# Own products of all chunks placed behind or among the last selected ones, with tangent rows taken back from DRAM

## What was changed

The own products no longer stand in round q + 7: chunk 0 stands in round 12, chunks 1 and 2 in 13, chunk 3 in 14, and chunks 4 to 6, 7 and 8, 9 and 10, and 11 in the rounds 15, 16, 17 and 18. The tangent rows of chunks 0 to 8 are stored to DRAM, and each own unit of these chunks loads its two tiles of them into its slot of A, behind the columns of adj. XT is written again once its store three chunks back has landed. The products of chunk 11 run first for all tiles of output half 0, then for half 1, and the first half is taken out of PSUM one count earlier than the second.

```diff
-TAIL_OWN = 14
-OWN_AFTER = {7: 3, 12: 4}
+OWN_PLAN = {12: ((0, 4),), 13: ((1, 1), (2, 2)), 14: ((3, 2),), 15: ((4, 0), (5, 0), (6, 0)), 16: ((7, 0), (8, 0)),
+    17: ((9, 0), (10, 0)), 18: ((11, 0),)}
+TAIL_WAIT = {15: 6, 16: 6, 17: 0, 18: 0}
+KEPT = 9
+STORE_BEFORE = 12
...
-        q = own_at(c, nch)
-        if q is not None:
-            own = [("own", c, 2 * q + i) for i in (0, 1)]
-            after = OWN_AFTER.get(c, 2)
-            mine = mine[:after] + own + mine[after:]
-        wait = TAIL_OWN if c > 14 else 0
+        for q, after in reversed(OWN_PLAN.get(c, ())):
+            mine[after:after] = [("own", c, 2 * q + i) for i in (0, 1)]
+        wait = TAIL_WAIT.get(c, 0)
...
+                    q = k // 2
+                    if q < KEPT:
+                        sp.wait_ge(S["xt_stored"], 16 * (q + 1))
+                        sp.dma_start(A[:, n % RING, 2 * OWN:2 * OWN + 2 * P],
+                                     xt_dram[q * P:(q + 1) * P, k % 2 * 2 * P:(k % 2 + 1) * 2 * P]).then_inc(S[f"ld{n % RING}"], 16)
+
+            def store_xt(q):
+
+                sp.wait_ge(S["h"], q + 1)
+                wait_n(sp, "xt_stored", 16 * q)
+                sp.dma_start(xt_dram[q * P:(q + 1) * P, :], XT[:, q % 3, :]).then_inc(S["xt_stored"], 16)
...
+                done = rows_at(c - 1)[2] if c > 2 else None
+                if done is not None and done < KEPT and c < 15:
+                    store_xt(done)
                 for n, unit in enumerate(UNITS):
                     if unit[1] == c and unit[0] == "own":
+                        if c == 15 and unit[2] == STORE_BEFORE:
+                            store_xt(KEPT - 1)
                         load_a(n)
...
                     if back >= 3:
-                        dve.wait_ge(S["used"], OWN_DONE[back - 3])
+                        dve.wait_ge(S["xt_stored"], 16 * (back - 2))
...
-                    dve.wait_ge(S["used"], 2 * NT)
+                    dve.wait_ge(S["used"], 2 * NT - 2 + 2 * o)
...
-                    pe.wait_ge(S["h"], q + 1)
+                    if q >= KEPT:
+                        pe.wait_ge(S["h"], q + 1)
                     if q == 0 and t == 0:
-                        pe.wait_ge(S["s1_gated"], GATED[2])
+                        pe.wait_ge(S["s1_gated"], GATED[8])
+                    if q == NCH - 1:
+
+                        if t == 1:
+                            wait_loaded(pe, n + 1)
+                        i, first = t // 2, t % 2 * 2
+                        for tile in (first, first + 1):
+                            at = (2 * n - k % 2 * 2 + tile)
+                            last = p.matmul(PS[:, 2 + i, 0:OW], XT[:, q % 3, blk(tile)], loaded(at)[:, i * OW:(i + 1) * OW],
+                                            start=False, stop=tile == BLK - 1)
+                        last.then_inc(S["used"], 1)
+                        return
+                    rows = A[:, n % RING, 2 * OWN + h * P:2 * OWN + (h + 1) * P] if q < KEPT else XT[:, q % 3, blk(t)]
                     for i in (0, 1):
-                        last = p.matmul(PS[:, 2 + i, 0:OW], XT[:, q % 3, blk(t)], loaded(m)[:, i * OW:(i + 1) * OW],
-                                        start=q == 0 and t == 0, stop=q == NCH - 1 and t == BLK - 1)
+                        last = p.matmul(PS[:, 2 + i, 0:OW], rows, loaded(m)[:, i * OW:(i + 1) * OW],
+                                        start=q == 0 and t == 0, stop=False)
```

More of the change, by code:

```diff
@@ L102, in chunk_at @@
     return c - SHIFT if SHIFT <= c <= nch + SHIFT - 1 else None
-def own_at(c, nch):
-    return chunk_at(c - 3, nch)
 def work(nch):
@@ L159, in build @@
     LAST = {g: max(IN_GROUP[g]) for g in range(len(GROUPS))}
-    OWN_DONE = {t[2] // 2: 2 * n + 2 for n, t in enumerate(UNITS) if t[0] == "own" and t[2] % 2}
     GATED = {f: i + 1 for i, f in enumerate(GATE_ORDER)}
@@ L174, in build, with parts @@
     LOADS = {}
+    def parts(kind, g, k):
+        return BLK // len(GROUPS[g]) if kind == "selected" else 2 if kind == "own" and k // 2 < KEPT else 1
     for n, t in enumerate(UNITS):
         same = [UNITS[i] for i in range(n % RING, n + 1, RING) if (UNITS[i][0] == "selected") == (t[0] == "selected")]
-        LOADS[n] = sum(BLK // len(GROUPS[g]) if kind == "selected" else 1 for kind, g, k in same)
+        LOADS[n] = sum(parts(*unit) for unit in same)
     with ExitStack() as ctx:
@@ L285, in build @@
         xg_dram = nc.dram_tensor("xg_scratch", [1 + N, P], F32).ap()
+        xt_dram = nc.dram_tensor("xt_scratch", [NCH * P, CW], F32).ap()
         x1_dram = nc.dram_tensor("x1_scratch", [NCH * P, CW], F32).ap()
@@ L297, in build @@
                 "hb_sq", "hb_norm", "hb_tanh", "hb_ready", "y2_ready", "rm_psum", "rm_ready", "bias_ready", "resid",
-                "s1_gated", "l0_mm", "tanh", "fused", "mx_read", "v1", "rs1", "nm1", "y1", "v2", "rs2", "nm2", "x1_ready", "x1_stored",
+                "s1_gated", "l0_mm", "tanh", "fused", "mx_read", "v1", "rs1", "nm1", "y1", "v2", "rs2", "nm2", "x1_ready", "x1_stored", "xt_stored",
                 "x1_tr", "x1t", "mx", "sq1", "m2m", "minv", "q", "tq", "n8", "inv8", "tc", "lns", "alphabeta", "scaled",
```

## The program it belongs to

```python
xn = n(x)                                  # with scale and shift
gate = hard choice of (xn @ Wn + bn + gumbel(u))
view2 = (adj * gate[:, None] * gate[None, :]) @ xn
fg = sigmoid([xn, view2] @ Wg + bg)
x1 = n(x + n(fg * (xn @ W1 + b1) + (1 - fg) * (view2 @ W2 + b2) + x))
h = proj(mobius_add(proj(mobius_matvec(weight, x1)), hyp_bias))
xt = logmap0(h)                            # the tangent rows
support = adj @ xt
out = n(x1 + proj(expmap0(relu(logmap0(proj(expmap0(support)))))))
```

## The kernel as it stood

| | before |
|---|---|
| median of 3 runs | 548.0 us (547.64 to 548.96) |
| profiled execution, time | 548.32 us |
| profiled execution, span of the slowest core | 546.6 us (cores 541.0 to 546.6) |
| mean granted TensorE clock of that core | 0.906 |
| busy: TensorE, VectorE, ScalarE, GpSimd | 446.5, 383.9, 300.9, 280.1 us |
| own products (L1319), 192 records | 67.3 us busy, 7% of the chain that ended last |
| low parts of the splits (L1007), 108 records | 131.2 us busy, 8% of that chain |
| DMA | 126.68 MB, mean 232 GB/s |

### Profiler output for the unedited kernel

One profiled execution on the slowest core, in us unless ns is written; L12 is line 12 of the kernel. 1 busy time (PEld: TensorE's weight loads), 2 busy tenths in 40 slices (PEclk: granted clock), 3 DMA queues, 4 the chain that ended last, 5 costly groups with the idle time before them and its releaser, 6 DMA issues.

```text
span 546.6 us, 6431 instructions; the slowest of 8 cores (541.0 to 546.6 us)
## 1 busy us (share of the span) xinstructions
PE 446.5 (82%) x1723; PEld 294.2 (54%) x1723; DVE 383.9 (70%) x1413; ACT 300.9 (55%) x627; POOL 280.1 (51%) x256
## 2 busy tenths in 40 slices
PE   7677999985999489859899988989989779865860
PEld 3565644344787347637566555556665547443530
DVE  4699880154878359697889788589885878677545
ACT  5678530134666234757385657385855565366632
POOL 4312006685874626853854758467865874214202
PEclk9555999997999889998999998999999998967795
DMA  7699699999999987889695969978994854283000
GB/s 215 135 334 346 221 289 295 307 305 326 314 329 267 307 271 219 226 249 267 189 311 169 285 197 311 262 208 246 289 332 120 274 152 176 72 313 116 1 0 29
DMA packets 40060, 126.68 MB, mean 232 GB/s; under 512 B 5201, under 2 KB 13442, under 8 KB 35154
## 3 DMA queue, kind: packets, MB, share of 16 engines
q0 software_dynamic: 17344, 73.74, 42.0%
q1 hardware_dynamic: 20450, 48.62, 31.6%
q10 hardware_dynamic: 2224, 3.83, 1.8%
HBM read 118.94 MB, written 7.23 MB: 231 GB/s over the span
## 4 chain that ended last, share of the span: by engine, by line
DVE 33%; PE 25%; POOL 13%; DMA 10%; issue 9%; ACT 8%; another core or an unknown queue 1%; ACTq 1%; SPq 0%; DVEq 0%; POOLq 0%
DVE AL L1007 8%; POOL A L617 7%; DMA A<-in_wide_dram,NODE 7%; PE PS L1319 7%; PE PS L1356 6%; DVE BS L918 4%; ACT AH L791 3%; PE PS L1349 3%; DMA A<-in_panels_dram,NODE 2%; POOL p_inv L677 2%; POOL XGF L622 2%; PE PS L1277 2%; DVE EQP L988 1%; PE PS L1406 1%; DMA XALL<-in_x_dram 1%
## 5 line engine op out<-in xcount | busy, mean ns | idle before, releaser
L1007 DVE TENSOR_TENSOR AL<-A,AH 128x1024 fp32r<-128x1024 f32 x108 | 131.2, 1243 | 45.0 <-ACT AH L791 31.3
L791 ACT ACTIVATE AH<-A 128x1024 fp32r<-128x1024 f32 x108 | 108.9, 1046 | 53.3 <-DMA A<-in_wide_dram,NODE 27.8
L1277 PE MATMUL PS<-AH,XGH 128*128 128x512 f32 x216 | 79.6, 442 | 40.1 <-DVE AL L1007 32.9
L617 POOL DMA_INDIRECT A<-in_panels_dram,NODE x72 | 87.7, 1219 | 39.9 <-issue 15.5
L1277 PEld LDWEIGHTS PS<-AH,XGH 128*128 128x128 f32 x216 | 39.7, 196 | 65.0 <-DVE AL L1007 49.0
L1279 PE MATMUL PS<-AL,XGH 128*128 128x512 f32 x216 | 72.6, 410 | 1.9 <-issue 1.9
L1281 PE MATMUL PS<-AH,XGL 128*128 128x512 f32 x216 | 71.3, 405 | 0.6 <-issue 0.6
L677 POOL TENSOR_TENSOR r_rs<-r_v,NHALF 128x4 f32<-128x4 f32 x24 | 29.8, 1242 | 77.0 <-DVE r_v L924 77.0
L1319 PE MATMUL PS<-A,XT 128*128 128x384 f32 x192 | 67.3, 501 | 1.3 <-DVE XT L1165 1.3
L1319 PEld LDWEIGHTS PS<-A,XT 128*128 128x128 f32 x192 | 37.1, 198 | 26.0 <-issue 5.7
L1279 PEld LDWEIGHTS PS<-AL,XGH 128*128 128x128 f32 x216 | 42.6, 197 | 13.4 <-issue 4.0
(11 more groups left out here) (241 smaller groups left out, 807.0 us busy)
## 6 DMA issues: line engine op xcount, KB each, us to landing
A<-in_near_dram SPq DMA_DIRECT2D x24, 768.0 KB
A<-in_dense_dram SPq DMA_DIRECT2D x12, 1024.0 KB
xg_scratch<-PICK SPq DMA_DIRECT2D x12, 256.0 KB
GB<-gate_scratch SPq DMA_DIRECT2D x12, 256.0 KB
XNT<-xnt_scratch SPq DMA_DIRECT2D x12, 256.0 KB
XR<-in_x_dram SPq DMA_DIRECT2D x12, 256.0 KB
XALL<-in_x_dram SPq DMA_DIRECT2D x2, 1024.0 KB, 10.4
A<-in_panels_dram,NODE POOLq DMA_INDIRECT x72
```

What stands on the lines that cost most here:

```text
L617: return pool.indirect_dma_start(out=out, out_offset=None, in_=source, in_offset=rows, element_offset=offset)
L791: a.activation(high(m), loaded(m), ACT.Copy).then_inc(S["hi"], 1)
L1007: v.tensor_tensor(low(m), loaded(m), high(m).bitcast(F32), ALU.subtract).then_inc(S["lo"], 1)
L1277: p.matmul(acc, hi, high(m)[:, cols], start=start, stop=False)
```

## Measured

The edit cost 2.7% of the run time.

The changed kernel took 562.85 us (median of four runs, 559.36 to 566.06), the kernel before, run beside it, 547.82 us: a ratio of 1.0273, with a 95% interval from 1.0222 to 1.0324. It is slower by 15 us.

The account below looks back on a forecast made before the run. The prediction took TensorE and VectorE to share the limit in the rounds and TensorE alone to bound the tail: 548 - 15 + 2.5 + 2.7 + 8.6 - 1 = 545.8 us, called 545 us for a higher clock, range 536 to 555 us.

Parts of the forecast that it names:

- The early rounds: Rounds 7 to 11: 27 us of TensorE time leave, VectorE becomes the limit, a little over half counted as gain, 15 us.
- Round 13: Round 13 gains one chunk while TensorE is busy only 17.52 of 24 us; charged 2.5 us of loss.
- The tail: Behind the rounds, TensorE alone bounds: transposes of chunk 11 2.7 us late, four chunks after them 8.6 us more, 1 us back.
- taking the result out in column halves: End of the tail: first output half starts 2.7 us earlier, but the end hangs on the second; 1 us back.
- The clock: Tail kept busier: a higher granted clock than the 0.86 of its last stretch, taking the forecast from 545.8 to 545 us.
- The rival named: Rounds, held by VectorE and its chain through ScalarE and GpSimd, give back only 8 us: 553 us; slower overall had chance 0.34.

## Review

### Why the prediction was wrong

The change moved the own products (each core's part of `adj @ xt`) out of the early rounds into late rounds and the tail. The forecast was 545 us, from 548 us; the kernel took 562.85 us.

The main cause: the change took work from rounds where TensorE had time to spare and put it where TensorE alone sets the end, and it put a waiting store ahead of the loads of a late round. With the loads issued ahead of the store the changed kernel took 556.0 instead of 562.85 us; with the own products of chunks 7 to 10 in the tail cut to an eighth of one output half (which leaves out a part of the result) it took 556.57 us; with both 550.03 us, against 547 us before the change. The two together are 12.8 us of the 15 us. The second cut also takes away work that stood in the tail before, so it shows what sets the end there rather than the exact price.

Two steps of the prediction failed, the gain in the early rounds and the cost of round 13. The times of rounds are those of core 3, from the write of one chunk's tangent rows to the next.

- **The early rounds, forecast at 15 us of gain.** The prediction counted on "a little over half" of the 27 us of TensorE time that leave rounds 7 to 11. Core 3 gained 5.5 us there (145.8 to 140.3 us). Cutting 20.2 us of these products out of the kernel before, with loads and order kept, moved the time by a ratio of 0.9992 (0.9966 to 1.0019): TensorE's time was worth nothing there. The prediction took an engine busy in 24.59 of 26 us to share the limit. With the work gone, TensorE was busy 13.9 us less, since the rest ran at a lower clock (0.93 instead of 0.99), and almost all of that turned into waits for VectorE's splits (8.8 to 14.8 us) and for ScalarE (0.3 to 7.3 us). The Trainium skill, page "Perfetto Trace Analysis", section "Identifying the Most-Contended Engine", says that TensorE's matmul busy share is not a good measure of how close one is to the roofline; the run is in line with it: TensorE was busy for 82% of the span, and 20.2 us of its products could go for nothing. What did bring the 5.5 us stays open: cutting the own loads as well moved the time as little (0.9993), and what is left, the order of the steps and the ring slots, was not tried.
- **Round 13, forecast at 2.5 us of loss.** It lost 11.6 us on core 3 (23.9 to 35.5 us). The prediction charged a part of TensorE's time for the second chunk (its 17.52 of 24 us busy came from a window that begins 7.6 us ahead of the round; in the round itself it was 18.04 of 23.87 us). It put the stores and loads of tangent rows at nothing, because the DMA is idle in the last stretch; but the store that did the harm stands in round 13, and what counted was its place on the queue that issues the loads, not the room on the DMA. The store of the tangent rows waits for the round before to end, and the loads for two chunks wait behind it; they left at 425.4 instead of 416.4 us. TensorE stood for 5.3 us, a gather on GpSimd waited 4.6 us for the slot of the ring that these products held, and VectorE waited 8.2 us (0.6 us before) for the step of the epilogue that GpSimd takes behind its gathers. Loads ahead of the store took TensorE's wait away, brought VectorE's down to 3.2 us, and saved 6.9 us of the time. The Trainium skill, page "Perfetto Trace Analysis", section "DMA Optimizations", says that it may make sense to give inputs and outputs separate issuing engines. No run here tried that; what was tried is a change of order within one queue. Round 13 still took 31.5 us then. In the trace the rest lies between the moment when that step's input is ready and the write (19.7 us, 11.6 us before the change), while GpSimd still issues gathers first; that is read from the trace and not shown by a run. A cut of the second chunk's products did not shorten the round (32.0 us), but the clock fell to 0.74 with it and TensorE was busy as long as before, so it settles nothing.
- **The tail, forecast at 10.3 us of loss.** The mechanism was right: TensorE bounds it alone, and the three chunks ahead of the transposes of chunk 11 cover the old wait. The sizes were a little high. The transposes came 2.0 us late (15.5 instead of 13.5 us behind the start of the own products; forecast 2.7), and the rest cost 6.1 us (28.2 instead of 22.1 us; forecast 8.6), since a chunk took 5.2 us at the full clock and the chunks before the change ran at a lower one. From the end of the own products to the end of the span it took 0.9 us less; the forecast had 1 us from taking the result out in column halves, and no run tried that alone.
- **The clock.** A tail kept busier did see a higher clock, as forecast: from the transposes of chunk 11 to the end of the own products it was 1.00 (TensorE busy 27.55 of 28.24 us), against 0.86 (20.09 of 22.13 us).
- **The rival named.** It had the rounds, held by VectorE and its chain, give back only 8 us and the time end at 553 us. That fits the early rounds better than the forecast, but rounds 7 to 14 together cost about 5 us instead of giving back, because of round 13.
- **What the balance of core 3 can't show.** From the first write of tangent rows on, core 3 lost 9.7 us between the two profiled executions, and the time grew by 15 us. The profiled execution before was one with a late median core (545.5 us): in twelve further executions of that kernel the median core took 542.1 us (the median of the twelve), against 554.4 to 555.4 us in the four of the changed kernel. The slowest core was 2.0 to 7.5 us behind its median in the twelve, and 2.2 to 9.8 us in the four, which is too few to say whether the cores drift further apart.

### What to carry to other kernels

A high busy share of an engine does not say that its work is worth anything: before moving work off it, cut that work out for one run and see whether the time moves. Look at the granted clock of that run too, since a cut that lowers the clock frees less time than it removes. A store that waits for a result must not stand ahead of loads on the same issuing queue when the loads could go earlier; read the issuing queue's timeline for a gap before any load that is awaited, and follow who waits for the slots that the late loads hold. Work deferred to a tail costs its full length there once the old idle time is filled.

### What the runs showed of the hardware

Taking work off TensorE lowered its clock. Over the five early rounds the granted clock was 0.99 before the change, 0.91 with the own products moved away, and 0.93 with them cut out of the kernel before; so part of these rounds ran at 1.2 GHz instead of 2.4 GHz. Of 20.2 us of products cut, 13.9 us came off TensorE's busy time. In round 13, with the loads issued ahead of the store, the clock was 1.00; with the second chunk's products cut from 5.32 to 1.77 us as well it was 0.74, and TensorE was busy just as long (24.71 against 24.83 us). In the tail with most products cut, the last chunk took 7.80 us instead of 5.32 us, at a granted clock of 0.69 instead of 1.00. So some of the time that removed work should free is given back by the work that stays.

A wait in the stream of the engine that issues transfers held everything behind it: SyncE's queue stood still from 412.6 to 425.03 us at a store that waited for its data, with loads behind it that needed nothing from that store.
